# Bilinear interaction of field pairs: the loads of the field tiles cut into 80, 35 and 13 partitions

## What was changed

Each load of a tile's fields, except those of the first tile, was one DMA over 128 partitions. It is now three DMAs, over partitions 0 to 79, 80 to 114 and 115 to 127, issued one after the other by SP at the same place. Each has a semaphore of its own for each of the two buffers, and PE waits for all three where it waited for one. The bytes, their place and all other instructions are as before.

```diff
--- before.py
+++ after.py
@@ -19,6 +19,7 @@
 CHUNKS = 8
 RELIEF_EVERY = 4
 V_FIRST = 8
+V_PARTS = [slice(0, 80), slice(80, 115), slice(115, 128)]
 
 
 def cut_steps(fields, most):
@@ -126,7 +127,7 @@
         pad_cleared = sem("pad_cleared")
         w_loaded = [sem(f"w_loaded{k}") for k in range(W_STAGES)]
         v_first_loaded = [sem(f"v_first_loaded{k}") for k in range(2)]
-        v_loaded = [sem(f"v_loaded{b}") for b in range(2)]
+        v_loaded = [[sem(f"v_loaded{b}_{k}") for k in range(len(V_PARTS))] for b in range(2)]
         bank_turned = sem("bank_turned")
         bank_kept = sem("bank_kept")
         proj_ready = sem("proj_ready")
@@ -187,7 +188,8 @@
                 s = 2 * r + b
                 for c, ts in enumerate(chunks):
                     if c == (1 if is_first(r, b) else 0) and not last:
-                        sp.dma_start(v[1 - b][:, padded(0, F)], emb_rows[s + 1]).then_inc(v_loaded[1 - b], 16)
+                        for rows, part_loaded in zip(V_PARTS, v_loaded[1 - b]):
+                            sp.dma_start(v[1 - b][rows, padded(0, F)], emb_rows[s + 1, rows]).then_inc(part_loaded, 16)
                     on_dve, on_pool = products_before(r, b, ts[-1] + 1)
                     sp.wait_ge(product_ready, on_dve)
                     if any(relieved(r, b, t) for t in ts):
@@ -249,7 +251,8 @@
                         pe.wait_ge(product_ready, on_dve + 1)
                 if turn_after.get(t) == NG and not last_tile:
                     nr, nb = following(r, b)
-                    pe.wait_ge(v_loaded[nb], (nr + nb) * 16)
+                    for part_loaded in v_loaded[nb]:
+                        pe.wait_ge(part_loaded, (nr + nb) * 16)
                 for i, _, n, at in steps[t]:
                     pair = first_pair[t] + at
                     for half in range(2):
```

## What the kernel has to compute

```python
def setup_inputs():
    r_feature_emb: float32 [2048, 32, 64]     # batch, fields, embedding
    W:             float32 [496, 64, 64]      # one matrix for each pair of fields

def reference(r_feature_emb, L0_rec_W):
    PAIRS = np.array(list(combinations(range(32), 2)))     # 496 pairs (i, j), i < j
    v_i = feature_emb[:, PAIRS[:, 0], :]
    v_j = feature_emb[:, PAIRS[:, 1], :]
    proj = jnp.einsum('bpd,ped->bpe', v_i, W)
    return proj * v_j                                      # float32 [2048, 496, 64]
```

## Baseline

| | before |
|---|---|
| median of 3 runs | 706.97 us (706.07 to 707.07) |
| profiled execution: its own time | 708.01 us |
| profiled execution: span in the trace | 705.9 us |
| granted clock of PE, mean share of full speed | 0.95 |
| PE busy | 567.1 us (80%) |
| DVE busy | 470.2 us (67%) |
| ACT busy | 228.4 us (32%) |
| POOL busy | 283.0 us (40%) |
| moved by DMA | 285.23 MB, mean 404 GB/s |
| HBM read, written | 24.90 MB, 260.05 MB |

### Profiler output for the unedited kernel

One profiled execution on the slowest core, in us unless ns is written; L12 is line 12 of the kernel. 1 busy time (PEld: TensorE's weight loads), 2 busy tenths in 40 slices (PEclk: granted clock), 3 DMA queues, 4 the chain that ended last, 5 costly groups with the idle time before them and its releaser, 6 DMA issues.

```text
span 705.9 us, 11230 instructions
## 1 busy us (share of the span) xinstructions
PE 567.1 (80%) x4092; PEld 315.1 (45%) x4092; DVE 470.2 (67%) x586; ACT 228.4 (32%) x246; POOL 283.0 (40%) x158
## 2 busy tenths in 40 slices
PE   5989988886978878698777969789697887869880
PEld 3445553443534445363443536344353444436440
DVE  1756877675767767577675758667576776757771
ACT  3665332322323223233222332223232322323320
POOL 0000544344453443535444444434444444353550
PEclk9999999998999999989999999989999999999996
DMA  8977999999999999999999999999999999999995
GB/s 298 414 334 296 360 430 425 431 426 428 428 418 431 416 431 423 417 412 386 433 428 431 417 391 429 394 417 395 421 433 394 428 395 434 412 410 406 427 427 233
DMA packets 25364, 285.23 MB, mean 404 GB/s; under 512 B 2816, under 2 KB 2816, under 8 KB 7040
## 3 DMA queue, kind: packets, MB, share of 16 engines
q1 hardware_dynamic: 23760, 282.08, 96.2%
q10 hardware_dynamic: 1584, 2.88, 1.1%
HBM read 24.90 MB, written 260.05 MB: 404 GB/s over the span
## 4 chain that ended last, share of the span: by engine, by line
issue 45%; POOL 35%; PE 9%; DMA 4%; ACT 1%; DVE 1%; POOLq 1%; DVEq 0%; SPq 0%; ACTq 0%
POOL out_chunk L338 35%; PE proj L258 6%; DMA out_dram<-out_chunk 4%; PE turned L218 3%; DVE out_chunk L368 1%; PE turned L233 1%; ACT s_turned L297 1%; DMA v<-emb_dram 1%; ACT w_turned L288 1%; POOLq L335 1%; ACT out_chunk L305 0%; POOLq L347 0%; DVEq L108 0%; SPq L181 0%; DVEq L365 0%
## 5 line engine op out<-in xcount | busy, mean ns | idle before, releaser
L368 DVE TENSOR_TENSOR out_chunk<-proj,v 128x832 f32<-128x832 f32 (+11 forms) x586 | 470.2, 844 | 220.8 <-DMA out_dram<-out_chunk 115.5
L258 PE MATMUL proj<-w_turned,s_turned 64*128 64x320 f32 (+15 forms) x2944 | 527.2, 494 | 110.7 <-DVE out_chunk L368 75.9
L338 POOL TENSOR_TENSOR out_chunk<-out_chunk,v 128x640 f32<-128x640 f32 (+7 forms) x150 | 282.1, 1881 | 404.6 <-ACT out_chunk L305 404.6
L258 PEld LDWEIGHTS proj<-w_turned,s_turned 64*128 64x128 f32 x2944 | 262.9, 196 | 323.7 <-DVE out_chunk L368 145.0
L305 ACT COPY out_chunk<-proj 128x640 f32<-128x640 f32 (+7 forms) x150 | 135.3, 902 | 373.1 <-DMA out_dram<-out_chunk 198.3
L297 ACT COPY s_turned<-turned 128x1024 f32<-128x1024 f32 x64 | 65.0, 1016 | 68.0 <-PE turned L233 68.0
L233 PEld LDWEIGHTS turned<-identity,v 64*128 64x128 f32 x1024 | 43.9, 141 | 32.1 <-issue 27.2
L233 PE MATMUL turned<-identity,v 64*128 64x64 f32 x1024 | 43.7, 225 | 7.2 <-DMA v<-emb_dram 6.1
L288 ACT COPY w_turned<-turned 128x512 f32<-128x512 f32 x31 | 33.1, 1099 | 16.5 <-PE turned L218 16.4
L218 PE MATMUL turned<-identity,w_stage 128*128 128x128 f32 x124 | 20.6, 297 | 4.8 <-ACT s_turned L297 4.8
L218 PEld LDWEIGHTS turned<-identity,w_stage 128*128 128x128 f32 x124 | 14.0, 148 | 18.8 <-issue 18.7
## 6 DMA issues: line engine op xcount, KB each, us to landing
out_dram<-out_chunk SPq DMA_DIRECT2D x32, 2112.0 KB, 15.2
out_dram<-out_chunk SPq DMA_DIRECT2D x16, 2240.0 KB, 14.7
out_dram<-out_chunk SPq DMA_DIRECT2D x16, 2016.0 KB, 14.3
out_dram<-out_chunk SPq DMA_DIRECT2D x16, 1952.0 KB, 18.0
out_dram<-out_chunk SPq DMA_DIRECT2D x16, 1888.0 KB, 16.8
out_dram<-out_chunk SPq DMA_DIRECT2D x16, 1824.0 KB, 17.5
out_dram<-out_chunk SPq DMA_DIRECT2D x16, 1728.0 KB, 14.6
v<-emb_dram SPq DMA_DIRECT2D x15, 1024.0 KB, 17.2
```

Source lines behind the costliest of these rows:

```text
L258: last = pe.matmul(proj[:, t % UNITS, half, at * HD:(at + n) * HD], s_turned[rows, window // TURNED, window % TURNED, :], w_turned[rows, p ...
L338: nc.gpsimd.tensor_tensor(chunk, chunk, v[b][:, padded(j, n)], ALU.mult).then_inc(relief_ready, 1)
L368: last = nc.vector.tensor_tensor(by_parity(out_chunk[:, c % OUT_RING, to:to + n * D]), proj[:, t % UNITS, :, at * HD:(at + n) * HD], by_pa ...
```

## Forecast, written ahead of the run

The prediction took transfers on the 16 DMA engines to bound the kernel. Three more rows on the fullest engine over 15 loads gave 13.7 us; it took 13.5 us over 707.0, so 720.5 us, range 709 to 726.

## Timing with the edit

Run time went up by 1.9%.

| | before | after |
|---|---|---|
| median | 707.02 us (706.07 to 709.41, 4 runs) | 721.21 us (720.27 to 724.76, 4 runs) |
| ratio | | 1.0187 (95% interval 1.0150 to 1.0223) |
| span in the trace | 705.9 us | 718.9 us |
| packets, of them under 512 B | 25364, 2816 | 25664, 3116 |
| first queue's share of the 16 engines' span | 96.2% | 95.1% |

What follows compares the result with a forecast made beforehand.

Steps and rivals of the forecast that it cites:

- How many engines a transfer uses: Later field loads: each part goes in equal whole rows, 80 on 16 engines, 35 on 7, 13 on 13.
- Which engines: Later field loads: all parts begin with the same engine, so the fullest carries 11 rows; a whole load has 8 an engine.
- That the fullest engine sets the time: Steady state: a store or slot is free only when its slowest share is in; 13.7 us over 15 loads.
- What costs nothing: Three semaphore waits on PE and two further issues of about 0.7 us each on SP cost nothing; SP runs ahead.
- 20 packets as small ones: Packet count before: 25364 less 20 small ones are 176 transfers of 128 rows and 16 completions.
- The price of a row: Field loads: one engine moves 26.9 GB/s, so a row takes 0.30 us and three rows 0.91 us.
- the rate of the plateau: Traffic slices before the change: about 430 GB/s, taken as the rate of the engines together.
- dearer rows: Slices dipping below 400 GB/s may mean a load's rows cost more, so the loss can exceed 13.7 us.
- its case in which the engines end equal: Rival: odd rows are cut finer or begin at the next free engine; time stays at 707.3 us; same 0.12.

## Looking back

### Why the prediction was right

The prediction was 720.5 us, in a range of 709 to 726; the change measured 721.21 us against 707.02. **The main cause of the 14.2 us is that the three DMAs share their rows unevenly over the 16 engines: the engines that serve all three carry 5 + 5 + 1 = 11 rows of a load, where the single DMA gave each of them 8, and the fullest engines set the pace of a kernel bound by transfers.** The steps, one by one:

- *How many engines a transfer uses.* The prediction supposed equal whole rows, on 16, 7 and 13 engines. The completion packets rose by exactly 300 = 15 loads x (7 + 13). It held in four further kernels: parts of 80, 32, 16 rows gave 480 more, of 80, 33, 15 rows 390, of 16, 63, 49 rows 240, and one added DMA of 119 rows 105 = 15 x 7. The Trainium skill, "DMA: Bandwidth & Descriptors", section "Why a DMA increments its semaphore by 16 and not by 1", says that the largest number of engines up to 16 that divides the rows is picked; all these counts agree.
- *Which engines.* The prediction supposed that all parts begin with the same engine. With parts of 16, 63 and 49 rows, 9 and 7 engines could have filled the 16 evenly, and the time would have stayed at 707 us. It took 736.71 us against 707.13, with the engines' mean share down to 0.95. In the third tile's first store, seven of its 16 engines completed within 2.1 us, two at 5.0 and 5.7 us, and seven at 9.8 to 11.7 us, as many as would be in one, two and all three parts. With the parts of the change, nine completed within 2.0 us and seven at 4.0 to 6.1 us; before it, all 16 within 2.1 us. The Trainium skill, "DMA: Bandwidth & Descriptors", the same section, says that a DMA issued by SP or ACT uses the lowest-numbered engines. The runs agree in that all parts share the same engines; no record here gives their numbers.
- *That the fullest engine sets the time.* In the steady part the mean DMA share went from 0.99 and 1.00 to 0.98 while the rate went from 415 and 414 GB/s to 407 and 404: the bytes are the same, and over the span the mean engine rests 28.9 us instead of 21.3. The other part of the 13.0 us that the traced span grew, 5.3 us, is longer packets, those of the stores, which the prediction did not foresee. With 119 rows of 2 KB on 7 engines beside an unchanged field load, where no part of the load is narrow, the kernel lost 19.7 us; the fullest engine's 17 packets of 84 ns give 15 x 17 x 0.084 = 21.4 us, the bytes spread evenly 8.5 us. The measured loss is near the first. The mean engine rests only 3.9 us more there, 10.0 us go into the added packets, and 6.0 us into longer packets of the stores and fields.
- *What costs nothing.* The prediction set two more issues and two more waits at zero. With the whole load in one DMA and two DMAs of 16 rows x 16 bytes behind it the ratio was 1.0001 (0.9978 to 1.0025). It also set aside 20 packets as small ones; they are those of the instruction queues, 0.27 MB together, and the sum does not use them.
- *The price of a row.* It was put at 0.30 us from the rate of the plateau. The median packet of a field row is 309 ns, before and after, and 15 x 3 x 0.309 = 13.9 us. But the mean is 391 ns before and 381 ns after, as the prediction allowed when it spoke of dearer rows; three rows at 381 ns would be 17.1 us.

One step was missing. The prediction took the uneven sharing to be the whole price of cutting, and for its case in which the engines end equal it gave 707.3 us. By the rule of whole rows, parts of 80, 32 and 16 rows put 8 rows on every engine, and that kernel, the balanced split, took 712.75 us against 707.13. The cause is not the count of DMAs, by the run with two tiny ones behind the whole load; the field rows themselves were slower, 457 ns in the mean. With 64, 32 and 32 rows interleaved over all partitions the packets were back at 393 ns and the time at 1.0009 of before (0.9983 to 1.0035). That would fit a limit on how fast a few neighbouring partitions can be written; no run tests it alone. The Trainium skill, "SBUF — State Buffer", section "Door 1: The DMA port swizzle", says that a transfer's bandwidth depends on how many of 16 ports its partitions reach, and that partitions 0 to 63 reach only 8 of them. The two kernels agree with that in direction; the port of a packet is not recorded, so the mechanism is argued and the price is measured.

So the nearness of 720.5 to 721.21 us is partly luck. The price of three rows alone (13.9 us) and the loss of the balanced split (5.6 us) would add to 19.5 us, more than the 14.2 us measured, so the two do not simply add.

A rough product has both effects in it: rows on the fullest engine x mean field packet x 15 loads, from the packets of each trace. The last column is the rest of the mean engine over the span, in the same trace.

```
parts            rows  mean packet  product   over before   measured over before   rest
128 (before)       8     391 ns      46.9 us                                        21.3 us
80, 32, 16         8     457 ns      54.8 us      7.9 us        5.6 us              17.4 us
80, 33, 15         9     442 ns      59.7 us     12.8 us        8.9 us              22.0 us
80, 35, 13        11     381 ns      62.9 us     16.0 us       14.2 us              28.9 us
16, 63, 49        15     357 ns      80.3 us     33.4 us       29.6 us              47.8 us
```

The order is right throughout and the sizes are 13 to 44% too large; the mean is over all engines, and the fullest engine's own packets can't be picked out. The rest shows the uneven sharing more plainly: from the balanced split on, with one, three and seven rows more on the fullest engines, it grows by 4.6, 11.5 and 30.4 us, where 309 ns a row would give 4.6, 13.9 and 32.4 us. These are single traces, whose own times lie up to 2.4 us from the medians.

What stays open is how much of the 14.2 us comes from slower packets of the narrow parts, the blocks of neighbouring partitions. Taking away what the balanced split costs leaves 14.2 - 5.6 = 8.6 us for three rows. But in the changed kernel the mean field packet is not above that of before, which leaves room for nearly all of the 14.2 us. So uneven sharing is worth an estimated 8.6 to 14.2 us; the lower bound is uncertain by some 3 us, by the intervals of the two ratios, and the 11.5 us of rest lie between the two. It is the main part, and its exact size is not shown.

### What to carry to other kernels

Where transfers are the limit, count the rows of the fullest DMA engine, not the bytes: cut a load so that every part's number of rows is a multiple of 16, because here 80 + 35 + 13 rows cost 14.2 us in 15 loads of 1 MB that nobody waited for. No cut was faster than the single DMA. If a load has to be cut, let every part reach over the whole tile, by columns or by interleaved partitions (only the latter was run); blocks of neighbouring partitions cost 0.8% even when balanced. The signs in a profile are a DMA share that falls below its plateau while the kernel still waits for stores (uneven sharing; but with 119 rows of 2 KB loaded beside, on 7 engines, the share stayed at 0.99), or a full share with a lower rate (slower packets), and the count of packets under 512 B tells how many engines each transfer used.

### What the runs showed of the hardware

- Parts of neighbouring partitions are slow from the first load on. In the first of the 15 loads the mean field packet was 310 ns with one DMA, 311 ns with three interleaved parts, and 451 ns with blocks of 80, 32 and 16 rows.
- In the later 14 loads even the single DMA's rows have a mean of 397 ns. Equal rows don't keep the engines level: before the change the first and the last completion of one store lie 0.2 us apart at the least, in the first tile, and 6.1 to 8.5 us apart from the sixth tile on. So a load's rows meet others at different times on each engine, and that is one reason, not tested, why the products above are only roughly right.
- Small transfers behind a large one were free: 30 DMAs with 960 packets more left the ratio at 1.0001.
